# The tiny term of a masked attention: one product added by VectorE in place of four among the last tiles

## The diff under test

The four f32 products of the tiny term (two for each bank, between tile 30 and tile 31) go. TensorE makes one f32 product `tiny x y_total` into the bank `turned`, just ahead of the values of tile 27. ScalarE copies it to SBUF, in its program behind the exponential of tile 28, the upper weights of tile 27 and the upper half of `v` for tiles 28 to 31. VectorE adds the copy to both banks, in its program behind the lower weights of tile 28; TensorE waits for these two additions before the values of tile 28.

```diff
--- before.py
+++ after.py
@@ -60,6 +60,9 @@
 DEV_STEPS = (22, 23)
 
 
+TINY_TILE = MT - 4
+
+
 def build(nc, x, y, adj_t, out):
     f32, f16, bf16 = mybir.dt.float32, mybir.dt.float16, mybir.dt.bfloat16
     ALU, ACT, AX = mybir.AluOpType, mybir.ActivationFunctionType, mybir.AxisListType
@@ -78,6 +81,7 @@
 
         ident = sb("ident", [P, P])
         tiny = sb("tiny", [P, P])
+        tiny_row = sb("tiny_row", [P, ACC_W])
         neg_half = sb("neg_half", [P, MT])
         warm = sb("warm", [P, BANK], f16)
 
@@ -154,6 +158,8 @@
         v_hi_done, v_ready = sem("v_hi_done"), sem("v_ready")
         ratio_done, summed_early, rescaled = sem("ratio_done"), sem("summed_early"), sem("rescaled")
         folded, total_done = sem("folded"), sem("total_done")
+        total_spread, tiny_row_done = sem("total_spread"), sem("tiny_row_done")
+        summed_late, tiny_added = sem("summed_late"), sem("tiny_added")
         scores_ready, exp_ready, masked = sem("scores_ready"), sem("exp_ready"), sem("masked")
         wall_ready, absent_done = sem("wall_ready"), sem("absent_done")
         hi_ready, lo_ready, summed, sums_ready = (sem("hi_ready"), sem("lo_ready"), sem("summed"),
@@ -399,6 +405,9 @@
                     if s - 1 == EARLY_TILES:
                         act.wait_ge(y_scale_done, 2)
                     v_hi(s - 1, s - 1 + BATCH)
+                if t == TINY_TILE:
+                    act.wait_ge(total_spread, 1)
+                    act.copy(tiny_row[:], turned[:, 0:ACC_W]).then_inc(tiny_row_done, 1)
             for t in range(MT - LAG, MT):
                 weights_hi(t)
 
@@ -452,6 +461,17 @@
                     dve.wait_ge(summed, EARLY_TILES)
                 row_sums = sums[i][:, 0:PER_BANK * ACC_W].rearrange("p (j w) -> p j w", w=ACC_W)[:, :, 0:D]
                 dve.tensor_scalar(row_sums, row_sums, scale_ratio[:, 0:1], None, ALU.mult).then_inc(rescaled, 1)
+
+            def add_tiny(i):
+
+                dve.wait_ge(tiny_row_done, 1)
+                if i == 0:
+                    dve.wait_ge(summed_late, 1)
+                else:
+                    dve.wait_ge(summed, TINY_TILE)
+                row_sums = sums[i][:, 0:PER_BANK * ACC_W].rearrange("p (j w) -> p j w", w=ACC_W)
+                dve.tensor_tensor(row_sums, row_sums, tiny_row[:].unsqueeze(1).to_broadcast([P, PER_BANK, ACC_W]),
+                                  ALU.add).then_inc(tiny_added, 1)
 
             def mask(t):
                 if t in WALL_TILES:
@@ -553,6 +573,9 @@
                     y_lo(b)
                 if s % BATCH == 1:
                     v_lo(s - 1, s - 1 + BATCH, s // BATCH + 2)
+                if t == TINY_TILE + 1:
+                    add_tiny(0)
+                    add_tiny(1)
             for t in range(MT - LAG, MT):
                 weights_lo(t)
 
@@ -641,10 +664,6 @@
                     last = pe.transpose(turned[:, j * P:(j + 1) * P], unit_y[:, b % 2, j, :], ident[:])
                 last.then_inc(y_turned, 1)
 
-            def add_tiny(j):
-                bank, o = rows_sums(j)
-                pe.matmul(bank[:, o:o + ACC_W], tiny[:], y_total[:], start=False, stop=False, skip_group_check=True)
-
 
             def keep_warm(bank, count):
 
@@ -690,6 +709,10 @@
                     if t == BOUND_STEP - 1:
                         pe.wait_ge(ymax_done, 2)
                     turn(b)
+                if t == TINY_TILE - 1:
+                    pe.wait_ge(total_done, 1)
+                    pe.wait_ge(y_split, BATCHES + 1)
+                    pe.matmul(turned[:, 0:ACC_W], tiny[:], y_total[:], start=True, stop=True).then_inc(total_spread, 1)
                 if t < MT - 2:
                     if t == 0:
                         pe.wait_ge(ymax_done, 1)
@@ -697,9 +720,13 @@
                     for j in range(NT):
                         if t == EARLY_TILES and j % PER_BANK == 0:
                             pe.wait_ge(rescaled, j // PER_BANK + 1)
+                        if t == TINY_TILE and j % PER_BANK == 0:
+                            pe.wait_ge(tiny_added, j // PER_BANK + 1)
                         last = add_values(t, j)
                         if t == EARLY_TILES - 1 and j == PER_BANK - 1:
                             last.then_inc(summed_early, 1)
+                        if t == TINY_TILE - 1 and j == PER_BANK - 1:
+                            last.then_inc(summed_late, 1)
                     last.then_inc(summed, 1)
                 if t == 0:
                     score(AHEAD)
@@ -715,9 +742,6 @@
                 values_ready(MT - 2)
                 for j in row_tiles:
                     add_values(MT - 2, j)
-                pe.wait_ge(total_done, 1)
-                for j in row_tiles:
-                    add_tiny(j)
                 values_ready(MT - 1)
                 for j in row_tiles:
                     last = add_values(MT - 1, j)
```

## The program it belongs to

```python
cos = _l2norm(x) @ _l2norm(y).T            # x here is h, the layer-normed, rectified input
masked = cos + (1.0 - adj) * NEG           # NEG = -1e10
P = jax.nn.softmax(masked, axis=-1)
return 0.5 * (P @ y) + 0.5 * x             # added to the input x
```

## The kernel as it stood

| | |
|---|---|
| time, median of 3 runs | 73.18 us (73.16 to 73.48) |
| the profiled execution: its time | 73.06 us |
| the profiled execution: span of its slowest core | 71.3 us (cores 69.6 to 71.3) |
| TensorE matmul busy | 59.8 us, 84% of the span, 559 instructions |
| VectorE busy | 58.7 us, 82% |
| ScalarE busy | 51.9 us, 73% |
| GpSimd busy | 47.3 us, 66% |

### One profiled run, no edit

The page is one execution under the profiler, slowest core; times in us unless marked ns, Lnnn a source line. Parts: engine busy times, 40 slices in busy tenths (PEclk is TensorE's granted clock), DMA queues, the critical chain, the costliest instruction groups (busy, mean ns, idle before and its releaser), DMA issues.

```text
span 71.3 us, 1631 instructions; the slowest of 8 cores (69.6 to 71.3 us)
## 1 busy us (share of the span) xinstructions
PE 59.8 (84%) x559; PEld 40.6 (57%) x559; DVE 58.7 (82%) x140; ACT 51.9 (73%) x133; POOL 47.3 (66%) x63
## 2 busy tenths in 40 slices
PE   0079999995998699979994899999999999999800
PEld 0033544533674486658663577686777866799700
DVE  0075859989999999999999969599989999996550
ACT  5139479867799799995962699949799999972000
POOL 5803947488956099999997999999963999100000
PEclk9999999999999999999999999999999999999999
DMA  0979999899999999999820000000000000000022
GB/s 8 274 189 289 389 285 182 269 326 402 386 315 345 345 345 352 303 343 326 310 78 0 0 5 0 0 9 0 0 0 0 0 0 9 0 0 0 5 75 72
DMA packets 3464, 11.11 MB, mean 156 GB/s; under 512 B 384, under 2 KB 640, under 8 KB 3456
## 3 DMA queue, kind: packets, MB, share of 16 engines
q1 hardware_dynamic: 3456, 11.01, 47.7%
HBM read 10.75 MB, written 0.26 MB: 154 GB/s over the span
## 4 chain that ended last, share of the span: by engine, by line
PE 59%; DVE 24%; issue 7%; DMA 4%; ACT 1%; DVEq 1%
PE scores L599 7%; PE sums L632 7%; PE scores L652 7%; PE sums L633 7%; PE sums L630 7%; DVE w_lo L469 7%; PE scores L602 7%; PE scores L605 7%; DVE scores L462 5%; DVE v L432 5%; DMA x_sb<-x 4%; PE scores L609 3%; PE turned L641 3%; DVE squares_y L410 2%; DVE yt_lo L428 2%
## 5 line engine op out<-in xcount | busy, mean ns | idle before, releaser
L630 PE MATMUL sums<-v,w_hi 128*128 128x129 f16 x128 | 23.4, 220 | 0.8 <-DVE v L432 0.8
L632 PE MATMUL sums<-v,w_hi 128*128 128x128 f16 x128 | 23.4, 222 | 0.0
L633 PE MATMUL sums<-v,w_lo 128*128 128x129 f16 x128 | 23.4, 218 | 0.0
L351 ACT ACTIVATE w_hi<-scores 128x512 f16<-128x512 f32 x32 | 19.1, 597 | 4.5 <-DVE scores L462 4.3
L469 DVE SCALAR_TENSOR_TENSOR w_lo<-scores,w_hi 128x512 f16<-128x512 f32 x32 | 21.7, 680 | 0.5
L340 ACT ACTIVATE scores<-scores 128x512 f32<-128x512 f32 x32 | 19.0, 597 | 0.0
L599 PE MATMUL scores<-xt_hi,yt_hi 128*128 128x512 f16 x32 | 12.2, 380 | 2.8 <-DVE w_lo L469 2.6
L630 PEld LDWEIGHTS sums<-v,w_hi 128*128 128x128 f16 x128 | 12.4, 96 | 3.7 <-issue 1.2
L632 PEld LDWEIGHTS sums<-v,w_hi 128*128 128x128 f16 x128 | 12.4, 97 | 2.6
L633 PEld LDWEIGHTS sums<-v,w_lo 128*128 128x128 f16 x128 | 12.7, 99 | 0.0
L605 PE MATMUL scores<-xt_hi,yt_lo 128*128 128x512 f16 x32 | 12.1, 379 | 0.0
(11 more groups left out here) (80 smaller groups left out, 81.4 us busy)
## 6 DMA issues: line engine op xcount, KB each, us to landing
adj<-adj_t SPq DMA_DIRECT2D x16, 512.0 KB, 17.5
y_sb<-y SPq DMA_DIRECT2D x3, 512.0 KB, 11.0
y_sb<-y SPq DMA_DIRECT2D x2, 256.0 KB, 4.2
x_sb<-x SPq DMA_DIRECT2D x1, 256.0 KB, 3.1
out<-result SPq DMA_DIRECT2D x2, 128.0 KB, 2.0
```

The source lines that it names most:

```text
L351: act.activation(w_hi[:, t % W_SLOTS, :], weights_of(t), ACT.Copy, scale=PSCALE).then_inc(hi_ready, 1)
L630: pe.matmul(bank[:, o:o + ACC_W], hi, high, start=(t == 0 and j % PER_BANK == 0), stop=False, skip_group_check=True)
L632: pe.matmul(bank[:, o:o + D], hi, low, start=False, stop=False, skip_group_check=True)
L633: return pe.matmul(bank[:, o:o + ACC_W], lo, high, start=False, stop=(t == MT - 1), skip_group_check=True)
```

## Timing with the edit

Slower: a run takes 4.0% more time than it did.

The changed kernel takes 75.97 us (median of 4 runs, 75.83 to 76.30) beside 73.28 us for the kernel before on the same chip. The ratio is 1.040, with a 95% interval of 1.036 to 1.045, so the change makes the kernel about 2.7 us slower.

A forecast was written before the change was run, and what follows sets the result against it. The prediction took TensorE to bound the kernel where the change acts. Tile 31 starting 3.2 us late, less up to 0.4 us at the division, gave 2.8 to 3.2 us more: 76.2 us, range 75.4 to 77.0 us.

The forecast's parts named there:

- ScalarE's wait: On ScalarE between last v copy and exponential of tile 29: the copy waits for TensorE, starting that exponential 2.9 us late.
- The chain behind it: VectorE from mask of tile 29 to lower weights 31, without slack: last lower weights end near 68.85 instead of 65.41 us.
- The additions: VectorE's two additions of the tiny row, behind lower weights 28: estimated like a bank's rescaling, adding 0.8 us.
- The gain from the four products: TensorE ahead of tile 31: two groups each hold it back about 0.5 us; only the first lies on the path.
- the forecast's other case: ScalarE's wait hidden, additions fit VectorE's idle 1.3 us, only the 0.5 us gain stays: 72.7 us; chance of faster 0.03.
- The division: VectorE after tile 31: may come up to 0.4 us sooner, since no f32 products follow.
- The sum of 2.8 to 3.2 us: Whole kernel: tile 31 starts 3.2 us late, division up to 0.4 us sooner, giving the net slowdown.

## Looking back

### Why the prediction was right, and where its steps missed

The main cause of the slowdown from 73.28 to 75.97 us is a wait that the change put into ScalarE's program: the copy of the tiny product stands ahead of the exponential of tile 29, and ScalarE sat idle for 2.56 us until TensorE, which is behind ScalarE at this point, had come to tile 27. The same kernel without VectorE's additions, with this wait kept, still took 75.70 us where the kernel before took 72.98 us; with the product made three tiles earlier, so that the wait vanished and the additions stayed, it took 74.43 us. The two costs, 2.7 us and 1.45 us, do not add up to more than the 2.7 us of the whole change, since the additions run in a chain that the wait has already made late. The forecast was 76.2 us, from 2.8 to 3.2 us on top of the kernel before.

- **ScalarE's wait.** The forecast put the exponential of tile 29 at 63.45 us, 2.9 us late. Counted from the start of the last v copy, ScalarE's work just ahead of it, it started after 3.46 us instead of 0.61 us, so 2.85 us late. This step held. From the start of the tiny product to that exponential the forecast counted 0.65 us (0.4 us for the product and its signal, 0.25 us for the copy, both estimates without a row behind them); the trace has 0.64 us (63.38 to 64.02 us). The trace agrees: the exponential of tile 29, whose last score product had started at 59.59 us, stood behind the copy while ScalarE sat idle for those 2.56 us.
- **The chain behind it.** Behind that exponential VectorE masks tile 29, makes the lower weights of tiles 28 to 31 and now adds the tiny row. The forecast had the last lower weights 3.4 us late. Counted from the v copy they came 8.61 us instead of 5.45 us after it, 3.16 us late. The additions were put too high: the forecast counted them at 0.8 us in full, and they took 0.76 us of VectorE's time, but the stretch from the mask of tile 29 to the last weights grew by only 0.51 us (from 4.01 to 4.52 us). With the additions left out the last weights came only 0.34 us sooner, since VectorE then waited 0.23 us for ScalarE's late upper weights.
- **The gain from the four products.** This is the step that failed. The four f32 products stood in two groups, one ahead of tile 31 in each bank. The forecast held that tile 31 can start 0.5 us sooner without each group and that the first group's 0.5 us lies on the path. With the four products left out and nothing in their place, the kernel took 72.90 us beside 72.98 us (ratio 0.996 to 1.002). Tile 31 waits for VectorE's last lower weights: it started at 65.96 us, just after they ended at 65.91 us, while the last product of tile 30 had started at 65.64 us. Only 0.24 us of the group had lain past that point. So the forecast's other case, in which ScalarE's wait is hidden and the 0.5 us gain alone stays (72.7 us), had no such gain to rest on.
- **The division.** The forecast let VectorE's first division, behind tile 31, come up to 0.4 us sooner, since no f32 products follow tile 31's. It did come sooner on the cores with a full clock: 0.71 us after the last weights, instead of 1.30 us. Of these 0.59 us, 0.23 us are the group ahead of tile 31. The given reason does not account for the other 0.36 us: with the f32 products gone but without the additions, the distance was 1.07 to 1.08 us on every core, and 0.71 us in the kernels that have the additions and a full clock. What in the additions brings it is not settled by these runs.
- **The clock.** The forecast did not think of it. After TensorE's gap of 1.92 us the granted clock fell to 0.50 on four of eight cores, and there the division came 1.02 to 1.22 us after the last weights instead of 0.71 us. With the gap filled by products of zeros the clock stayed at 1.00 on all cores, and the kernel took 75.56 us (ratio 1.034 to 1.039, against 1.036 to 1.045 for the whole change), so this is a small part at most. The Trainium skill, in "TensorE: Matmul & The Clock Gate", section "What's actually happening", describes a gate with a level of 1.2 and one of 2.4 GHz that follows how busy the engine has been. The trace agrees with both levels (0.50 and 1.00 of full speed).

The sum of 2.8 to 3.2 us took the last weights 3.4 us late, tile 31 0.24 us less late than they, and the division up to 0.4 us sooner. On a core with a full clock these came out at 3.16, 0.23 and 0.36 us, so that the division was 2.57 us late; on the four cores whose clock fell it was 2.9 to 3.1 us late. The 0.5 us gain was never a term of this sum, which already had the smaller 0.24 us in it, so its failure did not move the forecast. That the sum came as close as it did to the measured 2.7 us is in part luck: the 0.36 us came, but not for the reason given, and the clock, which the forecast did not have, pushed the other way.

### What to carry to other kernels

Where an engine runs ahead, its lead is what hides the others' waits. A small helper step that waits for an engine behind it spends that lead at once, so look in the timeline at what each engine does at the moment when the other reaches the spot, and place the producer early enough: here three tiles earlier gave back half the loss. Before counting a removed piece of work as a gain, look for the next wait right behind it: about half of a 0.5 us group was only covering a wait that ended nearly as late. And two costs in one chain overlap, so measure each alone and both together before naming shares.

### What the runs showed that was not expected

- A gap of about 1.9 us in TensorE's work was followed by half clock on four cores of eight and by full clock on the other four, in one execution; over four executions, by the mean granted clock, it was 16 cores of 32. A gap of 1.48 us (63.90 + 0.22 to 65.60 us, in the kernel without additions) left all eight at 1.00 through 70 us.
- The first division starts 1.07 to 1.08 us after the last lower weights in the two kernels that have neither the f32 products at the end nor VectorE's additions, and 0.70 to 0.71 us after them in the kernels with the additions and a full clock. The f32 products are not what makes the difference: counted from the last product of the first bank's sums, the division starts 0.72 to 0.73 us later on every core of the three kernels without additions, the kernel before among them, and 0.35 to 0.36 us later in those with additions and a full clock. The profile names no wait for it: its chain of waits has 0.41 us of "issue" (time in which the engine waited for nothing that the profile shows) ahead of the division in the kernel without a tiny term, and 0.04 us on core 0 of the changed kernel.
